# State-space attention: a new plan of a row's sixteen steps, the decay chain cut into pieces

## The diff under test

The plan of the 16 steps is new: decays are projected in steps 0 and 1, their softplus follows in steps 1 to 3, the scan in 7, the logarithms in 5, the last sums in 11 and 12, and projections and convolutions lie in the steps from 4 on. The product of the steps with the rate moves to GpSimd. The scan runs backward from each block's end, so that the subtraction of the block's total is not needed. The floors before the logarithm become a bias of `Ln` and a `max` within a later instruction. The square roots and reciprocals become `exp(-0.5 ln)`, and ScalarE loads a table set for exponent and logarithm by name, and Silu's ahead of the Silus. A semaphore hand-over in `masked_rows` and the qk products are shortened.

```diff
-    A_AT = {0: [("X", 0), ("X", 1)], 1: [("D", 0)], 2: [("D", 1), ("D", 2)], 3: [("D", 3), ("X", 2)], 4: [("XT", 1), ("QK", 0)],
-            6: [("TU", 0), ("TU", 1)], 7: [("X", 3)], 8: [("X", 4), ("XT", 2), ("TN", 0), ("TN", 1)], 9: [("X", 5)], 10: [("X", 6)],
-            12: [("X", 7), ("XT", 3), ("XT", 4), ("XT", 5)], 13: [("X", 8)]}
-    CONV_AT = {0: 0, 1: 1, 3: 2, 7: 3, 8: 4, 9: 5, 10: 6, 12: 7, 13: 8}
-    SILU_AT = {3: (0, 1), 7: (2,), 11: (3, 4, 5), 15: (6, 7, 8)}
+    A_AT = {0: [("D", 0), ("D", 1)], 1: [("D", 2), ("D", 3)], 4: [("X", 0), ("X", 1)], 5: [("X", 2)], 8: [("X", 3), ("X", 4)],
+            9: [("X", 5), ("QK", 0), ("XT", 1), ("XT", 2)], 10: [("TU", 0), ("TU", 1)], 12: [("X", 6), ("X", 7), ("TN", 0), ("TN", 1)],
+            13: [("X", 8), ("XT", 3), ("XT", 4), ("XT", 5)]}
+    CONV_AT = {4: 0, 5: 1, 6: 2, 8: 3, 9: 4, 10: 5, 12: 6, 13: 7, 14: 8}
+    SILU_AT = {7: (0, 1, 2), 11: (3, 4, 5), 15: (6, 7, 8)}
...
-                    if s == FIRST + 3:
+                    if s == FIRST + 5:
                         for n in range(1, NBLK):
                             sync.dma_start(c.x[:, 4 * n:4 * n + 4, :], c.dram["x"][:, 4 * n:4 * n + 4, :]).then_inc(sig("x_others"), 16)
...
-                    a(rstd[:, rows, 1], rstd[:, rows, 0], ACT.Sqrt).then_inc(sig("std"), 1)
+                    a(rstd[:, rows, 1], rstd[:, rows, 0], ACT.Ln).then_inc(sig("log_var"), 1)
+                    act.wait_ge(sig("log_var"), n)
+                    a(rstd[:, rows, 2], rstd[:, rows, 1], ACT.Exp, scale=-0.5).then_inc(sig("rstd"), 1)
...
+                        if at == 5:
+                            act.wait_ge(sig("direct"), rho + 1)
+                            act.wait_ge(sig("steps"), rho + 1)
+                            for i in range(2):
+                                a(sp[:, i], sp[:, i], ACT.Ln, bias=tiny[:, 0:1]).then_inc(sig("logs"), 1)
+                    if at % GRP == 3:
+                        nc.scalar.preload_act_table(ACT.Silu)
                         if rho < B:
-                            for p in SILU_AT[at]:
+                            for p in SILU_AT.get(at, ()):
                                 silu(rho, p)
                         if 0 <= s + 1 < PAIRS:
                             take_rises(s + 1)
                             gates(s + 1)
                             gates(s + 3)
+                        nc.scalar.preload_act_table_set("natural_log_exp_and_others")
...
+                def scale_steps(rho):
+
+                    pool.wait_ge(sig("softplus"), rho + 1)
+                    for m in range(MH):
+                        last = nc.gpsimd.tensor_scalar(R[rho % 2][:, m, :], sp[:, 1, m, :], nega[:, m:m + 1], None, ALU.mult)
+                    last.then_inc(sig("steps"), 1)
...
-                    ins.then_inc(sig("ru"), 1)
-                    dve.wait_ge(sig("ru"), g + 1)
-                    vec.sem_inc(rv.emptied, 1)
+                    rv.empty(vec.tensor_tensor(ru[g % 2][:], bank[:].rearrange("p (j t) -> p j t", j=2),
+                                               um[:].unsqueeze(1).to_broadcast([P, 2, T]), ALU.mult))
...
-                    vec.scalar_tensor_tensor(out=f(sp[:, i]), in0=f(pre[:, i]), scalar=-1.0, in1=f(pre[:, i]),
-                                             op0=ALU.mult, op1=ALU.max).then_inc(sig("magnitude"), 1)
+                    vec.tensor_scalar(f(sp[:, i]).bitcast(I32), f(pre[:, i]).bitcast(I32), 0x7FFFFFFF, None, ALU.bitwise_and).then_inc(sig("magnitude"), 1)
...
                 def scan(rho):
+
                     g = R[rho % 2]
-                    vec.tensor_tensor(f(pre[:, 1]), f(sp[:, 0]), f(sp[:, 1]), ALU.mult).then_inc(sig("direct"), 1)
-                    for m in range(MH):
-                        last = vec.tensor_scalar(g[:, m, :], sp[:, 1, m, :], nega[:, m:m + 1], None, ALU.mult)
-                    ch.link(last)
-                    dve.wait_ge(sig("direct"), rho + 1)
-                    vec.tensor_scalar(f(sp[:, 0]), f(sp[:, 0]), 1e-9, None, ALU.max)
-                    vec.tensor_scalar(f(sp[:, 1]), f(sp[:, 1]), 1e-37, None, ALU.max).then_inc(sig("floored"), 1)
+                    dve.wait_ge(sig("steps"), rho + 1)
                     for m in range(MH):
                         for t in range(TB):
-                            ts = slice(t * P, (t + 1) * P)
-                            last = vec.tensor_tensor_scan(gcT[:, m, ts], ones[:], g[:, m, ts], 0.0, ALU.mult, ALU.add)
+                            first, end = t * P, (t + 1) * P - 1
+                            back = lambda a: a[:, m, first:end][:, ::-1]
+                            after = lambda a: a[:, m, first + 1:end + 1][:, ::-1]
+                            last = vec.tensor_tensor_scan(back(gcT), ones[:, 0:P - 1], after(g), 0.0, ALU.mult, ALU.subtract)
                     ch.link(last)
-                    by_block = gcT[:].rearrange("p m (b t) -> p m b t", b=TB)
-                    ch.link(vec.tensor_copy(gend[:], by_block[:, :, :, P - 1]))
-                    ch.link(vec.tensor_tensor(by_block, by_block, gend[:].unsqueeze(3).to_broadcast([P, MH, TB, P]), ALU.subtract))
+                    ch.link(vec.tensor_tensor(gend[:], g[:, :, P], gcT[:, :, P], ALU.subtract))
...
                     if rho < B:
-                        if at == 2:
+                        if at == 1:
                             magnitude(rho, 0)
-                        if at == 3:
                             magnitude(rho, 1)
...
-                        if at == 4:
-                            softplus(rho)
+                        if at == 7:
+                            scan(rho)
+                        if at == 9:
                             products(rho)
-                        if at == 5:
-                            scan(rho)
-                        if at == 6:
+                        if at == 10:
                             direct(rho)
+                        if at == 11:
+                            offset(rho)
                             levels(rho)
-                        if at == 7:
-                            offset(rho)
-                        if at == 8:
+                        if at == 12:
                             biases(rho)
```

More of the change, by code:

```diff
@@ L2547, in items_at @@
         rho, a = s // NPH + 1, s % NPH
-        keys = [("XT", rho - 1, p) for p in (6, 7, 8)] if a == 0 and 1 <= rho <= B else []
+        keys = [("F", s - 1, 0)] if s % 2 == 1 and 0 <= s - 1 < PAIRS else []
         if rho < B:
@@ L2552, in items_at @@
             keys += [("N", n, k) for n in BLOCK_AT.get(a, []) for k in range(KD)] if rho == 0 else []
-        if s % 2 == 1 and 0 <= s - 1 and s - 1 < PAIRS:
-            keys.append(("F", s - 1, 0))
+        if a == 1 and 1 <= rho <= B:
+            keys += [("XT", rho - 1, p) for p in (6, 7, 8)]
         if a == 3 and rho >= 2:
@@ L2579, in layer0_attn @@
         pick, pick8 = sb("pick", [P, 2, P]), sb("pick8", [P, GRP, P])
-        um, vm, tri = sb("um", [P, T]), sb("vm", [P, P]), sb("tri", [P, P])
-        ones = sb("ones", [P, P])
+        um, vm, near = sb("um", [P, T]), sb("vm", [P, P]), sb("near", [P, 3, P])
+        ones, tiny = near[:, 1, :], sb("tiny", [P, 1])
         row = lambda n: w[n].rearrange("(a n) -> a n", a=1)
@@ L2598, in layer0_attn @@
         qk = [sb(f"qk{i}", [P, 3 * P]) for i in range(2)]
-        gend = sb("gend", [P, MH, TB])
+        gend = sb("gend", [P, MH])
         rise = [sb(f"rise{i}", [P, GRP, P]) for i in range(2)]
@@ L2686, in project @@
                     bank, x, q = claim(("X", rho, p)), rows_of(rho), chunk(rho, p)
-                    if p == 0 and rho % 2 == 0:
-                        taken(pe, ("N", rho // 2, KD - 1))
                     pe.wait_ge(sig(f"wx{q % 3}"), 16 * (q // 3 + 1))
@@ L2697, in decays @@
                     i, m = n // 2, n % 2 * 2
+                    if n == 0 and rho % 2 == 0:
+                        taken(pe, ("N", rho // 2, KD - 1))
                     if rho == 0 and m == 0:
@@ L2772, in exponents @@
                 def exponents(g):
-                    pe.wait_ge(sig("ru"), g + 1)
+                    pe.wait_ge(rv.emptied, g + 1)
                     bank = rs.claim(pe)
@@ L2954, in _ @@
                             take_x_turned(0, k)
-                    if s == FIRST + 7:
+                    if s == FIRST + 8:
                         spreads(2, slice(4, NT))
@@ L2960, in _ @@
                         exps(s)
-                    if at == 0 and 1 <= rho <= B:
-                        for p in (6, 7, 8):
-                            take_x(rho - 1, p)
+                    if at == 4 and rho >= 2:
+                        act.wait_ge(sig("mean_sq"), rho - 1)
+                        a(ss[:, :, 2], ss[:, :, 1], ACT.Ln).then_inc(sig("log_mean_sq"), 1)
+                        act.wait_ge(sig("log_mean_sq"), rho - 1)
+                        a(ss[:, :, 3], ss[:, :, 2], ACT.Exp, scale=-0.5).then_inc(sig("rms"), 1)
                     if rho < B:
```

(97 more changed lines are left out.)

21 lines of the change are left out of this document (5 added, 16 removed).

## What the kernel has to compute

```python
xBC = sum(xp[:, i:i + T, :] * conv_w[:, i] for i in range(4))     # causal convolution
x, Bm, Cm = split(silu(xBC))
dt  = softplus(dt + dt_bias)
g   = -exp(A_log) * dt
lam = softplus(L * dl)                       # 15 levels for each head
gc  = cumsum(g, axis=1)
decay = exp(where(causal, gc[t] - gc[s], -inf))
att = (Cm . Bm) * decay * lam[level(t, s)]   # level: Fenwick-tree partition of the prefix
y   = att @ (x * dt) + x * D
yz  = y * silu(z)
y   = yz * rsqrt(mean(yz * yz) + 1e-5) * norm_w
out = y @ out_proj_w.T + out_proj_b
```

## Where the time went without the edit

| what | before |
|---|---|
| time, median of three runs | 3799.43 us |
| profiled execution's own span | 3782.3 us |
| TensorE busy, whole span | 2988.6 us (79%) |
| VectorE busy, whole span | 2358.6 us (62%) |
| ScalarE busy, whole span | 1790.9 us (47%) |
| GpSimd busy, whole span | 719.5 us (19%) |
| mean granted TensorE clock, whole span | 0.901 |
| ScalarE table loads before `exps`, up to 900 us | 41 of 1283 ns |
| ScalarE table loads before `silu`, up to 900 us | 29 of 1283 ns |

### Its profile

One profiled execution on the slowest core, in us unless ns is written; L12 is line 12 of the kernel. 1 busy time (PEld: TensorE's weight loads), 2 busy tenths in 40 slices (PEclk: granted clock), 3 DMA queues, 4 the chain that ended last, 5 costly groups with the idle time before them and its releaser, 6 DMA issues. The chain is left out here.

```text
span 3782.3 us, 54983 instructions
## 1 busy us (share of the span) xinstructions
PE 2988.6 (79%) x18517; PEld 2137.4 (57%) x18517; DVE 2358.6 (62%) x5264; ACT 1790.9 (47%) x4260; POOL 719.5 (19%) x833
## 2 busy tenths in 40 slices
PE   6889988998877888377677671596799858888697
PEld 5667766676656567255455331444598435555485
DVE  6776777667566423777678768697511485555423
ACT  6666666666432222577577364402333325556221
POOL 2000000000110322155345100000111002334422
PEclk8999999999989799699899885798799979999798
DMA  3110111011100477000000000000497101000476
GB/s 122 37 34 29 46 37 37 26 48 32 42 4 1 146 248 260 16 2 2 25 10 4 26 0 0 3 0 10 150 349 266 48 25 36 24 24 12 151 256 212
DMA packets 109525, 264.75 MB, mean 70 GB/s; under 512 B 16928, under 2 KB 71456, under 8 KB 104384
## 3 DMA queue, kind: packets, MB, share of 16 engines
q1 hardware_dynamic: 92896, 228.95, 18.1%
q0 software_dynamic: 8688, 23.78, 1.7%
q10 hardware_dynamic: 7664, 8.51, 0.7%
HBM read 213.65 MB, written 47.54 MB: 69 GB/s over the span
## 5 line engine op out<-in xcount | busy, mean ns | idle before, releaser
L3019 POOL TENSOR_TENSOR L0a_sum_sq<-L0a_sum_sq,L0a_sq 128x512 f32<-128x512 f32 x56 | 76.5, 1366 | 890.6 <-ACT L0a_sq L2942 890.6
L1296 POOL TENSOR_TENSOR L3x_p<-L3x_p,L3x_rsum 128x512 f32<-128x512 f32 x128 | 133.0, 1040 | 445.1 <-DVE L3x_rsum L1377 445.1
L3093 DVE SCALAR_TENSOR_TENSOR L0a_xf<-L0a_xc,L0a_conv,L0a_xf 128x256 f32<-128x256 f32 x432 | 191.3, 510 | 21.7 <-ACT L0a_xf L2907 20.4
L2847 ACT ACTIVATE L0a_ex<-bank,L0a_nb 128x128 f32<-128x128 f32 x512 | 144.7, 368 | 96.8 <-PE bank L2776 96.2
L3102 DVE TENSOR_TENSOR L0a_ru<-bank,L0a_um 128x512 f32<-128x512 f32 x128 | 88.0, 687 | 155.4 <-PE bank L2768 150.2
L1358 DVE SCALAR_TENSOR_TENSOR L3x_s<-bank,L3x_bias 128x512 f32<-128x512 f32 x128 | 86.3, 680 | 131.0 <-PE bank L1136 131.0
L1986 PE MATMUL bank<-L2a_half,L2a_diag 128*128 128x512 f32 x328 | 144.1, 601 | 28.4 <-ACT L2a_diag L1969 28.4
L2692 PE MATMUL bank<-x_feat,L0a_wx 128*128 128x256 f32 x576 | 152.4, 414 | 8.2 <-DVE L0a_coef L3178 6.7
L1296 POOL TENSOR_TENSOR L1x_p<-L1x_p,L1x_rsum 128x512 f32<-128x512 f32 x128 | 132.2, 1040 | 135.7 <-DVE L1x_rsum L1377 135.7
L1300 POOL TENSOR_TENSOR L1a_p<-L1a_p,L1a_rsum 128x128 f32<-128x128 f32 (+1 forms) x256 | 123.0, 506 | 135.9 <-DVE L1a_rsum L1377 133.8
L2692 PEld LDWEIGHTS bank<-x_feat,L0a_wx 128*128 128x128 f32 x576 | 113.5, 205 | 36.7 <-DVE L0a_coef L3178 9.2
(11 more groups left out here) (738 smaller groups left out, 8243.5 us busy)
## 6 DMA issues: line engine op xcount, KB each, us to landing
L2f_wt<-in_L2f_w SPq DMA_DIRECT2D x23, 2180.0 KB, 9.5
L0f_wt<-in_L0f_w SPq DMA_DIRECT2D x39, 898.0 KB, 6.1
L3f_wt<-in_L3f_w SPq DMA_DIRECT2D x39, 768.0 KB, 5.4
L0a_wx<-in_L0a_wx SPq DMA_DIRECT2D x72, 256.0 KB, 3.1
L0a_wz<-in_L0a_wz SPq DMA_DIRECT2D x32, 512.0 KB, 4.3
context_keys_values<-L2f_zeros ACTq DMA_DIRECT2D x32, 256.0 KB, 4.7
L0f_xs<-rows_by_expert SPq DMA_DIRECT2D x39, 128.5 KB, 3.3
L3f_xs<-rows_by_expert SPq DMA_DIRECT2D x39, 128.5 KB, 2.7
```

The source lines that it names most:

```text
L1296: last = nc.gpsimd.tensor_tensor(both, both, rsum[r % 2][:, i, :].unsqueeze(2).to_broadcast([P, S, NK]), ALU.mult)
L2847: last = a(ex[g % 3][:, j, b * P:(b + 1) * P], bank[:, at:at + P], ACT.Exp, bias=nb[r % 2][:, b, h:h + 1])
L3093: vec.scalar_tensor_tensor(out=xf[q % 4][:, j, :], in0=xc[q % 3][:, j, i:i + T], scalar=conv[:, 2 * p + j, i:i + 1], in1=xf[q % 4][:, j, : ...
```

## A guess before measuring

The tensor engine was taken to set the first stage's pace, losing 14.4 us a row, 101 us over seven rows; two thirds back, 67 us, with the rest untouched, gave 3,732 us, range 3,680 to 3,785.

## On the chip

Run time went down by 1.6%.

The changed kernel takes 3731.74 us, the median of four runs (3719.08 to 3736.67), beside 3794.59 us before, also the median of four (3787.58 to 3802.03). The ratio is 0.984, with a 95% interval of 0.9811 to 0.9868: some 61 us, or 1.6%, faster. The profiled execution has a span of 3731.0 us.

The account below looks back on a forecast made before the run.

Parts of the forecast that it names:

- one hole per row: First stage, 485 to 515 us: tensor engine busy 21.58 of 30 us at clock 0.72; 14.4 us lost in all.
- the decay block: VectorE's decay chain, ahead of the gating product that the next values matmul needs; that wait takes 52.0 us.
- 5.1 us a row of VectorE's work removed, and 1.5 us more: Subtract, rate products and floors leave VectorE's block, 5.1 us; absolute value and qk products give something like 1.5 us.
- Fewer table loads free ScalarE, which is not the limit: First stage: fewer table loads free ScalarE, which does not set the pace; no gain was given for it.
- The sum: 8.4 us idle plus about 6 us slower clock a row; seven of eight rows in the steady stretch, 101 us.
- Two thirds of 101 us back: First stage's steady stretch: 67 us expected back, as scan and last sums still stand in VectorE's queue.
- The start changes little: Start of the first stage, where projection now begins after the decays: little change, no size given.
- The way to slower: Serialised start, bunched convolutions and GpSimd products open holes of some 16 us a row, about 3,815 us; slower 0.06.

## Looking back

### Why the prediction was right or wrong

The main cause of the measured outcome is that the tensor engine loses less time in the first layer between its first and its last gating product: it was idle 85.3 us there before and is 46.5 us after, and its busy time for the same matmuls fell from 838.7 to 815.9 us as the granted clock rose from 0.95 to 0.98. Together that is 61.6 us, and the kernel takes 3731.7 instead of 3794.6 us. The largest wait behind the idle time, for VectorE's gating product, fell from 59.3 to 4.6 us; a new wait of 27.2 us, brought by the new plan, takes back half of that. The prediction was 3732 us, with 67 us to come from this place.

No single part of the change carries it. Building up from the kernel before, with the new plan alone it took 3777.2 us (ratio 0.9962). With the plan and the named tables it took 3751.1 us (0.9896). With the shorter hand-over as well it took 3731.6 us (0.9837), and the shorter work on VectorE then added nothing that shows (3731.7 us). In the old plan the order is another: the shorter work alone brought 29 us, the named tables alone 15 us, and all but the plan 47 of the some 61 us. In each step VectorE works off masked rows, gating product and attention product in this order, and the attention product needs ScalarE's exponents. All four parts act on this sequence, so what one part is worth depends on which others are already in; that they share it is read from the waits, not tested by itself.

- **The tensor engine sets the pace and loses one hole per row to the decay block: right.** Before, the tensor engine was idle for 8.4 of 30 us once a row, at a mean clock of 0.72, while VectorE worked off the decay block. This hole is gone. With the new plan alone the wait for the gating product was already down from 59.3 to 16.9 us.
- **5.1 us a row of VectorE's work removed, and 1.5 us more, as a cause: wrong in the new plan.** With all of VectorE's old work put back within the new plan, VectorE was busy 29 us more and the kernel took 3731.55 us, the same. The shorter work put alone into the old plan was worth 29 us. The forecast counted work and placement as one cause; they are in part two ways to the same gain, and beside the new placement, the named tables and the short hand-over the shorter work shows no gain.
- **"Fewer table loads free ScalarE, which is not the limit": this step failed.** The sum gave the tables nothing. With the three lines that name the tables taken out of the changed kernel, it took 3770.6 us, 39 us more, of which 30.6 us lie between the first and the last gating product. Added to the new plan alone the named tables were worth 26 us, and in the old plan 15 us. The step held for the kernel before, where VectorE's attention products waited 0.8 us in all for exponents. In the new plan they wait 22.8 us, and 42.9 us without the named tables. With the wait for the first convolution tap, the loads cost VectorE 28.4 us of waiting. The Trainium skill, "ScalarE: Activation LUTs", section "Table sets: the hidden batching unit", says that the set natural_log_exp_and_others holds both exponent and logarithm, so that one load serves both. The trace agrees: with the set loaded by name there are 64 loads between the first and the last gating product, and none between logarithms and exponents, where the kernel without the names has 104.
- **The hand-over was left out of the sum: missed.** VectorE waited 0.34 us for its own instruction, some 80 times, ahead of the gating product. With this wait put back alone into the changed kernel it took 3741.5 us, 10 us more, with intervals that overlap; from the first to the last gating product it was 12 us longer. With the new plan, the named tables and VectorE's old work, taking the wait out made 3751.1 us into 3731.6 us.
- **Two thirds of 101 us back, as the scan and the last sums stay: right in size, wrong in reason.** Two thirds of the sum's idle time (59 us in seven rows) and of its slower clock (42 us) are 39 and 28 us; measured were 38.8 and 22.8 us. What is left is not behind the scan. The tensor engine now waits 27.2 us in eight waits of up to 3.8 us for a bank that VectorE frees late, because its attention product waits for exponents; this wait is 26.9 to 27.6 us in every kernel with the new plan and appears in none with the old one. On ScalarE those stand behind a convolution's first tap, which itself waits 4.79 us for transposes, and a square. By the tables of the plan, the first tap of chunk 7 stands in step 12 and takes the buffer that the transposes of chunk 3 free in step 13; before, both stood in step 12. ScalarE's first taps wait 46.5 to 49.5 us in all for transposes in every kernel with the new plan, and no such wait appears with the old one. No run moves this tap, so what it costs is not measured. The timeline of the changed kernel (start, us, engine, line) shows one of the eight:

```profile
395.92 0.91 ACT L2909 ACTIVATE L0a_xf<-L0a_xc,L0a_conv 128x256 f32<-128x256 f32 x2 [4.79 <-PE bank L2710]
396.73 0.61 ACT L2944 ACTIVATE L0a_sq<-L0a_yzT 128x512 f32<-128x512 f32 x1
397.25 1.12 ACT L2847 ACTIVATE L0a_ex<-bank,L0a_nb 128x128 f32<-128x128 f32 x4
...
398.40 0.83 DVE L3121 TENSOR_TENSOR L0a_ex<-L0a_ex,L0a_qk 128x512 f32<-128x512 f32 x1 [3.17 <-ACT L0a_ex L2847]
399.15 0.41 DVE L3094 TENSOR_TENSOR L0a_far<-bank,L0a_rise 128x256 f32<-128x256 f32 x1
...
399.62 1.97 PE L2710 MATMUL bank<-ident,L0a_xf 128*128 128x128 f32 x8 [3.80 <-DVE L0a_far L3094]
```

- **The start changes little: right.** The first gating product came at 98.4 us before and at 97.2 us after.
- **The way to slower, new holes of some 16 us a row from bunched convolutions and products on GpSimd: did not happen.** One shorter hole a row did open, the one above, from the plan and not from GpSimd. The product with the rate takes 1.19 us on average on GpSimd against 0.37 us on VectorE, but it stands two steps ahead of ScalarE's logarithms and four ahead of the scan, and moving it back together with the rest of the old work changed nothing in the time. The 3,815 us given for this way do not follow from the sum's own terms: seven holes of 16 us in place of 14.4 us would be 11 us more, some 3,811 us.

That the number came out to within a microsecond is luck. The two thirds were not worked out from any row, the named tables and the hand-over stood at nothing in the sum, and the wait that the plan brings was not foreseen. The sum also started from 3799.4 us, where the median with a fourth run is 3794.6 us, so the gain of the medians is 63 us.

What stays open: whether the plan adds to the rest. The medians of the changed kernel and of the one with everything but the plan say 10 us, the ratios 13 us and the stretch between first and last gating product 11 us, but the intervals overlap. In the profiled pair the 11 us are busy time at a lower clock (827.9 beside 815.9 us) and not idle time (45.1 beside 46.5 us).

### What to carry to other kernels

Where engines hand one small product round in every step, look at what stands in each engine's queue ahead of that product, not at the engines' busy shares: here an engine that is busy two thirds of the time made the kernel 39 us slower when the names of its tables were taken out. A new plan can make an engine the limit that was none before, as the exponents show: VectorE waited 0.8 us for them before and 22.8 us after. Undo each part of such a change both ways, out of the new kernel and into the old one, since the same shortening was worth 29 us in one plan and nothing in the other. A hole in the tensor engine's work costs its idle time and again some part for the clock that it comes back with: here 38.8 us of idle time went, and 22.8 us of busy time with it.

### What the runs showed of the hardware

VectorE's product `xs`, which has two inputs in SBUF, takes longer when it begins under a running add of GpSimd. In the changed kernel it takes 0.68 us at the median, and 1.75 or 1.76 us in seven cases, all of which begin 0.2 to 0.5 us behind such an add. The timeline shows one of them, and then a case in which `xs` begins 0.02 us ahead of the add (start, us, engine, line).

```profile
347.25 1.44 POOL L3025 TENSOR_TENSOR L0a_sum_sq<-L0a_sum_sq,L0a_sq 128x512 f32<-128x512 f32 x1 [13.24 <-ACT L0a_sq L2944]
347.48 1.76 DVE L3083 TENSOR_TENSOR L0a_xs<-ctx_tok,L0a_coef 128x512 f32<-128x512 f32 x1
```

```profile
120.70 0.68 DVE L3083 TENSOR_TENSOR L0a_xs<-ctx_tok,L0a_coef 128x512 f32<-128x512 f32 x1
120.72 1.78 POOL L3025 TENSOR_TENSOR L0a_sum_sq<-L0a_sum_sq,L0a_sq 128x512 f32<-128x512 f32 x1 [12.39 <-ACT L0a_sq L2944]
121.30 1.49 DVE L3087 TENSOR_TENSOR L0a_xw<-ctx_tok,L0a_source_w 128x256 f32<-128x256 f32 x1
```

The Trainium skill, "SBUF — State Buffer", section "SBUF: two separate sides", says that VectorE and GpSimd share one pair of ports, that whichever starts first keeps it for its whole instruction, and that a VectorE instruction with two SBUF inputs contends for it when GpSimd reads SBUF. The trace agrees: in the first case GpSimd starts at 347.25 us, and VectorE's instruction, which starts 0.23 us later, ends 0.55 us after GpSimd's does. In the second, `xs` keeps its 0.68 us, while the add takes 1.78 us where most take 1.27 us, and the next product, `xw`, begins under the add and takes 1.49 us where its median is 0.42 us. Before the change `xs` never took more than 0.69 us, and `xw` took 1.49 us once. No run here separates what this costs the changed kernel.
